# A four-layer graph network on one core: sums over edges kept in SBUF by rank instead of stored and gathered back

## The chip, the core and the metric

The kernel runs on one core of a Trainium2 chip. The time is the device time of one launch in microseconds; the profile of one execution gives the rows that this text reads. TensorE is PE (its weight loads are PEld), VectorE is DVE, ScalarE is ACT, GpSimd is POOL, SyncE is SP.

## The reference, cut to what matters

6250 nodes with 128 features, 100000 edges sorted by their target `dst`. Four layers follow each other, each with a sum over the edges of a node, a residual and a layer norm:

```
def reference(x, src, dst, edge_attr_64, edge_weight, ...):
    x = layernorm(x + segment_sum(edge_weight[:, None] * x[src], dst))            # L0
    x = layernorm(x + gatv2(x, src, dst))             # L1: softmax over the edges of a node
    # L2: message = relu(relu([x[src], x[dst], edge_attr] @ W1 + b1) @ W2 + b2)
    #     agg = segment_sum(message, dst); layernorm(x + relu(agg @ Wn + bn)), scaled
    x = layernorm(x + message_layer(x, src, dst, edge_attr_64))
    # L3: nsum = segment_sum(x[src], dst); h = nsum / max(degree, 1)
    #     three channels from x @ w_self, h @ w_neigh, x @ w_id, mixed with gates per node
    return layernorm(x + channel_mix(x, src, dst))
```

## The kernel before

The edges are cut into 784 tiles of 128, taken four at a time: 196 **quads**. The nodes are cut into 49 blocks of 128, taken seven at a time: 7 **batches**. A layer is a **sweep** over the quads, then a **node phase** over the batches. `sweep(engine, stages, span, beside)` writes a loop for one engine: at step q it runs each stage in the order of the list, on quad q + lead. A stage waits on semaphores; an engine works in the order of its list, so a stage that waits holds up all behind it.

In a sweep POOL gathers the rows of the quad's sources, 128 at a time (line 442), into a ring of seven quads. ACT copies the indices (`srcq`, line 796), one quad for each that has been summed: the ring moves on only as sums are done (`partial_done`). Since the edges are sorted, the 128 edges of a tile go to few nodes: each edge has a **slot** within its tile. DVE makes for each quad a one-hot of the slots (layer 0: times the edge weight). PE, in `sum_partials`, takes the one-hot as weights and the rows as the moving operand and writes one partial sum per slot into a PSUM bank; ACT, in `put_partials` (line 783), copies the bank and stores 256 KB per quad into a table `partial` in DRAM. In layer 0, PE also counts the edges per node in a second accumulation (`count`), from two one-hots of DVE (`hist_one_hots`), that is, of the high and low parts of `dst`.

A node whose edges span tiles has several partial sums. After the sweep, `chain` gathers the last rows of the tiles (`tail_i`, line 454), PE adds them through a small matrix (`chain_sums`), and POOL adds them to the table (`head_i`, line 473). In the node phase, POOL gathers a row of the table for each node (line 484), seven times 128 per batch, and the layer's own work follows: in layer 0 two layer norms and the projections for layer 1; in layer 2 the product with `wn_s`, the update and two norms; in layer 3 the product with `w_n`, the gates and the last norm.

In layer 0 PE's stages are the sum and the count, both of quad q. DVE's stages are the one-hots and the count's one-hots, both of quad q, each waiting only for a free buffer of its ring (`partial_done` and `hist_done` of earlier quads). Layer 1 has scores, a maximum and weighing between the gather and the sum, layer 2 two matrix products, layer 3 nothing.

Of the kernel before, what the change touches and what calls it, by code (L numbers as in the profile page):

```python
# [43 lines left out]
P = 128  # L44
# [27 lines left out]
SLOT, WEIGHT, FIRST, HI, LO = range(5)  # L72
# [3 lines left out]
def gnn_program(nc, x, src_e, dst_t, prev_t, next_t, dst_e, last_row, weight_e, rel_t,  # L76
# [4 lines left out]
    with ExitStack() as ctx:  # L81
# [10 lines left out]
        part_d = [dram(f"partial{l}", (PROWS, ROWW if l == 1 else D)) for l in range(4)]  # L92
# [4 lines left out]
        rank0_d = dram("first_rank", (NT, 1), I32)  # L97

# [10 lines left out]
        rec = sb("rec", [P, NT, 5])  # L109
# [3 lines left out]
        chain_buf = sb("chain_buf", [P, CH * (CH + 1) // 2, TP])  # L113
        chain_m = chain_buf[0:TP]
        penc = sb("penc", [HEADS, 2, NT])
        node_row = sb("node_row", [P, NB + BT], I32)
        node_xr = sb("node_xr", [P, NB], I32)
        rdeg = sb("rdeg", [P, NB])
        rank0 = sb("rank0", [1, NT], I32)
# [27 lines left out]
        crec = sb("crec", [P, 2, TQ, 5])  # L147
# [4 lines left out]
        hist_b = chain_buf[:].rearrange("p c e -> p (c e)").bitcast(BF16)  # L152
# [8 lines left out]
        part_s = sb("part_s", [P, 2, TQ, ROWW])  # L161
# [4 lines left out]
        agg = sb("agg", [P, BT, ROWW])  # L166
# [14 lines left out]
        nwt = sb("nwt", [P, BT])  # L181
# [3 lines left out]
        histi = sb("histi", [NB, 2, P], I32)  # L185
        htot = sb("htot", [NB, 2])
# [17 lines left out]
        lrow_i, lrow = nview(h7, TP, I32)[:, 0:NT], nview(ht7, TP)[:, 0:NT]  # L204
# [15 lines left out]
        def part_ps(l, q, t):  # L220

            if l == 1:
                return bank[4 + t // 2][:, (t % 2) * ROWW:(t % 2 + 1) * ROWW]
            return partial_bank(l, q)[:, t * D:(t + 1) * D]
# [6 lines left out]
        pool_step = sem("pool_step")  # L231
# [21 lines left out]
        update_read, rel_cleared = sem("update_read"), sem("rel_cleared")  # L253
# [3 lines left out]
        mix_done, mix_copied, square_ready, mix_read, exp_wanted, exp_ready = (  # L257
            sem(n) for n in ("mix_done", "mix_copied", "square_ready", "mix_read", "exp_wanted", "exp_ready"))
# [33 lines left out]
        assert NIT // 2 == NBAT  # L292
# [5 lines left out]
        def states(b):  # L298
            return xa[:, bass.ds(b * BT, BT), :]

# [14 lines left out]
        def _(sp):  # L315
# [4 lines left out]
            sp.dma_start(lrow_i, bcast(last_row, TP)).then_inc(tables_in, 16)  # L320
# [35 lines left out]
            for l in range(4):  # L356
                w = part_d[l].shape[1]
                sp.dma_start(part_d[l][EPAD:, :].rearrange("(p r) f -> p r f", p=P),
                             zeros[:, 0:w].unsqueeze(1).broadcast_to([P, 7, w])).then_inc(zeroed, 16)
# [3 lines left out]
            sp.wait_ge(rows_saved, 16 * (2 + 2 * CH))  # L363

# [19 lines left out]
            store_node_rows(xl_d, 0)  # L384
# [5 lines left out]
            with sp.Fori(0, NBAT) as b:  # L390
                sp.wait_ge(state_ready, b + 1)
                sp.dma_start(x3_d[bass.ds(b * (BT * P), BT * P), :].rearrange("(j k) f -> k j f", k=P),
                             x7[:]).then_inc(state_stored, 16)
            with sp.Fori(0, NBAT) as b:
                sp.wait_ge(out_ready, b + 1)
                sp.dma_start(out[bass.ds(b * (BT * P), BT * P), :].rearrange("(j k) f -> k j f", k=P),
                             x7[:]).then_inc(out_stored, 16)
# [3 lines left out]
            for r in range(2):  # L401
                sp.wait_ge(partial_stored[r], 16 + 16 * 4 * NQ // 2)
# [3 lines left out]
        def _(pool):  # L406
# [40 lines left out]
            def chain(l):  # L447

                w = part_d[l].shape[1]
# [3 lines left out]
                def rows_in(buf, idx, c, of, done):  # L453
                    pool.indirect_dma_start(buf[:, c, 0:w], None, of,
                                            bass.IndirectOffsetOnAxis(idx[:, c:c + 1].bitcast(U32), 0)).then_inc(done, 16)

                for r in range(2):
                    pool.wait_ge(partial_stored[r], 16 + 16 * ((NQ // 2) * l + early // TQ // 2))
                for c in range(CH - 1):
                    rows_in(tails, tail_i, c, part_d[l][0:early * P, :], tails_in)  # L460
                for r in range(2):
                    pool.wait_ge(partial_stored[r], 16 + 16 * (l + 1) * NQ // 2)
                if l == 0:
                    pool.wait_ge(zeroed, 16 * 6)
                rows_in(tails, tail_i, CH - 1, part_d[l], last_tails_in)
                if l == 1:
                    for c in range(CH):
                        rows_in(heads, head_i, c, part_d[l], heads_in)
                    pool.wait_ge(chain_dve, 6)
                for c in range(CH):  # L470
                    if l != 1 and c in (0, 4):
                        pool.wait_ge(chain_dve, {0: 1, 2: 7, 3: 9}[l] + c // 4)
                    pool.indirect_dma_start(part_d[l], bass.IndirectOffsetOnAxis(head_i[:, c:c + 1].bitcast(U32), 0),
                                            heads[:, c, 0:w], None, **({} if l == 1 else {"compute_op": ALU.add})
                                            ).then_inc(chain_out, 16)
                pool.wait_ge(chain_out, 16 * CH * (l + 1))

            def node_rows_in(l, b):

                w = part_d[l].shape[1]  # L480
                pool.wait_ge(node_idx_ready, NBAT * l + b + 1)
# [1174 lines left out]
```

## Time and profile before

| | us |
|---|---|
| time, median of 3 runs (5987.33, 6009.83, 6009.88) | 6009.83 |
| the profiled execution, its own time | 6003.45 |
| its span in the trace | 6001.7 |
| PE busy | 3212.3 |
| POOL busy | 3382.5 |
| DVE busy | 2214.6 |
| ACT busy | 1117.7 |

The granted clock of PE is 0.692 of full speed on average. In the span, the sweep of layer 0 lies about from 10 to 1163, its node phase to 1389, layer 1 to 3092, the sweep of layer 2 to 4470 and its node phase to 4655, the sweep of layer 3 to 5796. Busy times are read against these stretches; the average over the span hides that each has another limit. "issue" as a releaser means that the engine waited for nothing that the profile shows.

### The profile page before, as it was taken

The page shows a single profiled execution, that of the slowest core. Times are in us where ns is not written, and L with a number is a line of the kernel's source. Part 1 is how long each engine was busy: PE and PEld are TensorE (multiplying, and loading weights), DVE is VectorE, ACT ScalarE, POOL GpSimd, SP SyncE. Part 2 cuts the span into 40 slices and gives each one's busy share as a digit, 9 for nine tenths or more (in the row PEclk, how much of TensorE's full clock was granted, in tenths as well). Part 3 has the DMA queues.
Part 4 walks back from the last instruction along what each step waited for, and adds up shares of the span by engine and source line. Part 5 has one row for each costly group of instructions (what it writes and reads, how often), then busy time and mean ns, then how long its engine had stood idle before and what let it go on. Part 6 is the DMA issues. An engine that isn't in the chain of part 4 may idle for free.

```text
span 6001.7 us, 76059 instructions
## 1 busy us (share of the span) xinstructions
PE 3212.3 (54%) x18493; PEld 2841.2 (47%) x18493; DVE 2214.6 (37%) x6640; ACT 1117.7 (19%) x3073; POOL 3382.5 (56%) x3514
## 2 busy tenths in 40 slices
PE   3344333325777777777336667767773444433344
PEld 2233323324666666666326666666673333322333
DVE  5344334443545555555432223323235111111117
ACT  1111111111222222222111111111123111111114
POOL 6666666555555555555465555555543666666662
PEclk7666656666777677777568888888885555655566
DMA  5453333313555555555136555555551333333331
GB/s 122 115 163 91 88 85 88 84 49 106 134 131 132 132 135 132 131 132 129 50 88 155 148 147 150 151 147 149 148 130 47 85 92 84 93 89 89 90 79 37
DMA packets 899701, 663.99 MB, mean 111 GB/s; under 512 B 109871, under 2 KB 829405, under 8 KB 899566
## 3 DMA queue, kind: packets, MB, share of 16 engines
q10 hardware_dynamic: 495632, 295.95, 18.2%
q0 software_dynamic: 113792, 229.18, 16.2%
q1 hardware_dynamic: 290142, 137.51, 8.2%
q14 instruction: 106, 0.87, 0.0%
q8 instruction: 29, 0.48, 0.0%
HBM read 414.27 MB, written 247.94 MB: 110 GB/s over the span
## 4 chain that ended last, share of the span: by engine, by line
another core or an unknown queue 31%; issue 21%; PE 17%; DVE 11%; ACTq 5%; ACT 5%; POOL 4%; DVEq 3%; DMA 2%; SPq 0%; POOLq 0%
PE bank L523 15%; ACTq L787 2%; ACT part_s L783 2%; PE bank L528 2%; POOL g L442 1%; DVE quads L1121 1%; ACTq L807 1%; ACT part_s L780 1%; DVEq L1117 1%; POOL agg L484 1%; DVE chain_buf L1134 1%; DVE msg L1426 1%; DVE quads L1124 1%; ACTq L810 1%
## 5 line engine op out<-in xcount | busy, mean ns | idle before, releaser
L523 PE MATMUL bank<-g,quads 128*128 128x128 f32 x3136 | 687.7, 374 | 1038.1 <-issue 738.2
L442 POOL DMA_INDIRECT g<-xl,srcq x784 | 756.1, 964 | 702.4 <-ACT srcq L796 482.1
L523 PEld LDWEIGHTS bank<-g,quads 128*128 128x128 f32 x3136 | 595.9, 275 | 1112.0 <-issue 1032.1
L442 POOL DMA_INDIRECT g<-a_src,srcq x784 | 758.4, 967 | 617.0 <-ACT srcq L796 375.2
L442 POOL DMA_INDIRECT g<-x,srcq x784 | 749.8, 956 | 431.6 <-issue 235.8
L442 POOL DMA_INDIRECT g<-in_x,srcq x784 | 744.9, 950 | 413.9 <-issue 236.8
L523 PE MATMUL bank<-quads,work 128*128 128x128 f32 x3136 | 735.2, 328 | 0.1
L528 PE MATMUL bank<-ident,g 128*128 128x128 f32 x1568 | 522.6, 333 | 357.4 <-DVE quads L1142 238.0
L523 PE MATMUL bank<-msg,quads 128*128 128x144 f32 (+1 forms) x3136 | 564.8, 333 | 251.5 <-DVE msg L1429 150.1
L523 PEld LDWEIGHTS bank<-quads,work 128*128 128x128 f32 x3136 | 622.9, 246 | 0.0
L523 PEld LDWEIGHTS bank<-msg,quads 128*128 128x128 f32 x3136 | 489.9, 230 | 277.0 <-issue 262.9
L796 ACT COPY srcq<-srct 128x4 int32 (+1 forms) x784 | 149.7, 191 | 2037.0 <-remote 1434.5
L1426 DVE TENSOR_TENSOR msg<-bank,b_b 128x512 f32<-128x512 f32 x196 | 135.6, 692 | 951.2 <-remote 501.9
L528 PEld LDWEIGHTS bank<-ident,g 128*128 128x128 f32 x1568 | 286.4, 183 | 363.0 <-issue 342.6
L1121 DVE TENSOR_SCALAR quads<-bank,crec 128x128 f32<-128x128 f32 x784 | 267.8, 404 | 483.9 <-remote 426.3
L1109 DVE TENSOR_TENSOR quads<-bank,rec 128x512 f32<-128x512 f32 x392 | 258.1, 683 | 429.6 <-remote 294.3
L783 ACT COPY part_s<-bank 128x512 f32<-128x512 f32 x588 | 343.8, 585 | 329.9 <-remote 178.0
L523 PE MATMUL bank<-w_s,quads 128*128 128x128 f32 x1568 | 271.2, 327 | 181.8 <-ACT quads L897 145.7
L523 PEld LDWEIGHTS bank<-w_s,quads 128*128 128x128 f32 x1568 | 238.0, 232 | 207.7 <-ACT quads L897 151.8
L523 PE MATMUL bank<-work,w1c 128*128 128x128 f32 x1568 | 327.2, 293 | 0.0
L897 ACT ACTIVATE quads<-bank,b1c 128x512 f32<-128x512 f32 x196 | 134.7, 687 | 875.6 <-remote 512.0
L484 POOL DMA_INDIRECT agg<-partial,nidx x196 | 194.5, 992 | 169.2 <-DVE nidx L1194 105.4
(302 smaller groups left out, 4455.3 us busy)
## 6 DMA issues: line engine op xcount, KB each, us to landing
partial<-part_s ACTq DMA_DIRECT2D x588, 256.0 KB
partial<-part_s ACTq DMA_DIRECT2D x196, 288.0 KB
work<-local_rank ACTq DMA_DIRECT2D x392, 128.0 KB
work<-xr_by_rank SPq DMA_DIRECT2D x784, 64.0 KB
work<-b_by_rank SPq DMA_DIRECT2D x784, 64.0 KB
work<-in_rel_t ACTq DMA_DIRECT2D x196, 128.0 KB
g<-in_x,srcq POOLq DMA_INDIRECT x784
g<-xl,srcq POOLq DMA_INDIRECT x784
```

The lines of the kernel that those rows point to most:

```text
L442: pool.indirect_dma_start(g[:, s * TQ + t, :], None, table, bass.IndirectOffsetOnAxis(srcq[:, s * TQ + t:s * TQ + t + 1].bitcast(U32), 0), ...
L484: pool.indirect_dma_start(agg[:, r, 0:w], None, part_d[l], bass.IndirectOffsetOnAxis(nidx[:, r:r + 1].bitcast(U32), 0)).then_inc(node_rows ...
L523: return nc.tensor.matmul(to, lhsT, rhs, start=start, stop=stop, skip_group_check=True)
L528: return nc.tensor.matmul(to, src, ident[0:k, 0:k], start=True, stop=stop, is_transpose=True, skip_group_check=True)
L780: last = nc.scalar.copy(part_s[:, r, 2 * h:2 * h + 2, :], bank[4 + h][:, 0:2 * w].rearrange("p (t f) -> p t f", f=w))
L783: last = nc.scalar.copy(part_s[:, r, :, 0:w], partial_bank(l, q)[:, :].rearrange("p (t f) -> p t f", f=w))
L787: act.dma_start(part_d[l][bass.ds(i * QE, QE), :].rearrange("(t s) f -> s t f", s=P), part_s[:, r, :, 0:w]).then_inc(partial_stored[r], 16)
L796: nc.scalar.copy(srcq[:, s * TQ:(s + 1) * TQ], srct[:, bass.ds(i * TQ + RING * TQ, TQ)]).then_inc(src_idx_ready, 1)
L897: nc.scalar.activation(hid[:, r, :], bank[r][:, :], ACT.Relu, bias=b1c[:, 0:1]).then_inc(hidden_ready, 1)
L1109: v.tensor_tensor(onehot[:, to], *every_tile(P, i, SLOT), ALU.is_equal).then_inc(onehot_ready, 1)
L1121: last = v.tensor_scalar(onehot[:, to, t, :], iota_ps, crec[:, r, t, SLOT:SLOT + 1], crec[:, r, t, WEIGHT:WEIGHT + 1], ALU.is_equal, ALU.mult)
L1426: v.tensor_tensor(to, bank[2 + r][:, :].rearrange("p (t f) -> p t f", f=D), b2_b[:].unsqueeze(1).broadcast_to([P, TQ, D]), ALU.add)
```

## The change

In layers 0, 2 and 3 each edge's place is now its **rank**: the number of its target among the nodes that have edges, counted from the first rank of its quad (`LRANK`). `acc` holds in SBUF one column of 128 features for every rank. Per quad, PE zeroes a whole bank with a product over 512 columns, then multiplies the rows (as weights) with the one-hot of ranks (moving), each tile into the bank at a column offset that it loads into registers (`offs`); DVE adds the bank to `acc` at the first rank of the quad (`rank0`). No copy, no store, no chain, no gather for these layers; layer 1 keeps all of them.

```
-            sweep(pe, [(sum_partials(0, gathered_rhs, None), 0), (count, 0)], 2)
+            sweep(pe, [(sum_ranks(0, gathered_rows, None), 0), (count, HIST_LEAD)], 2, tables_on_pe)
-            sweep(dve, [(one_hots(0), 0), (hist_one_hots, 0)], 2)
+            sweep(dve, [(accumulate(0), 0), (weighted_ranks, 5), (hist_one_hots, HIST_LEAD)], 2, tables)
-            sweep(act, [(refill(partial_done, FILLS), 0), (put_partials(0), 0)], 2)
+            sweep(act, [(refill(partial_done, FILLS), 0)], 2)
-            sweep(dve, [(messages, 1), (transposed_one_hots(2, TQ + 2), 3), (equal_slots(2), 2)])
+            sweep(dve, [(messages, 1), (transposed_one_hots(2, TQ + 2), 3), (equal_slots(2), 2), (accumulate(2), 0)])
-            sweep(dve, [(equal_slots(3), 0)], 2, own_gate)
+            sweep(dve, [(accumulate(3), 0), (equal_slots(3), 5)], 2, own_gate)
+PARTIAL_BANKS = {0: (4, 5, 6, 0), 2: (4, 6), 3: (4, 6, 5, 2)}
+HIST_LEAD = 7
...
+            def sum_ranks(l, rows_of, rows_ready):
+                def stage(n, q):
+                    i, r = n * QB + q, q % ONEHOT_RING[l]
+                    at, to = NQ * l + i, partial_bank(l, q)
+                    off = loaded_values(mybir.EngineType.PE, offs, i * TQ, TQ, QE - P)
+                    pe.wait_ge(partial_copied, FILLS + at + 1 - len(PARTIAL_BANKS[l]))
+                    mm(to[:, :], zeros[0:1, 0:P // 2].bitcast(BF16), ones_b[0:1, :].unsqueeze(1).broadcast_to([1, TQ, P]),
+                       stop=False)
+                    pe.wait_ge(onehot_ready, at + 1)
...
+                    for t in range(TQ):
+                        last = mm(to[:, bass.ds(off[t], P)], rows_of(q, t), onehot[:, r, t, :], start=False, stop=t == TQ - 1)
+                    last.then_inc(partial_done, 1)
+                return stage
...
+            def accumulate(l):
+                def stage(n, q):
+                    i = n * QB + q
+                    first = loaded_values(mybir.EngineType.DVE, rank0, i * TQ, 1, NPAD)[0]
+                    window = acc[:, bass.ds(first, QE)]
+                    dve.drain()
+                    dve.wait_ge(partial_done, FILLS + NQ * l + i + 1)
+                    v.tensor_tensor(window, partial_bank(l, q)[:, :], window, ALU.add).then_inc(partial_copied, 1)
+                return stage
...
+            def weighted_ranks(n, q):
+                i, to = n * QB + q, q % ONEHOT_RING[0]
+                dve.wait_ge(partial_done, FILLS + i + 1 - ONEHOT_RING[0])
+                v.tensor_tensor(onehot[:, to], *every_tile(P, i, LRANK), ALU.is_equal)
+                dve.drain()
+                v.tensor_tensor(onehot[:, to], onehot[:, to], of_tiles(rec, P, i, WEIGHT), ALU.mult).then_inc(onehot_ready, 1)
```

In a node phase, SP loads for each of the batch's seven blocks a window of 128 columns of `acc` from the block's first rank (`load_blocks`, transfers within SBUF) and the ranks of its nodes; a one-hot of these is made by DVE in layer 0 and by POOL in layers 2 and 3 (there also times the reciprocal degree). PE flips the windows (layer 0) or multiplies them by `wn_s` or `w_n` as they are, ACT copies the result, and PE picks each node's row with the one-hot (`select_sums`):

```
+                for r in range(BT):
+                    sp.dma_start(wins[:, at % 2, r, :], acc[:, bass.ds(first[r], P)]).then_inc(block_in[at % 2], 16)
...
+                for r in range(BT):
+                    to = bank[2 + r // 4][:, (r % 4) * D:(r % 4 + 1) * D]
+                    last = mm(to, sel[:, at % 2, r, :], rows[:, at % 2, r, :], stop=bias_row is None)
```

Layer 0's node phase also makes the statistics of its two norms at once, the tables that depend on the count are made in the last turn of its sweep (`tables`, `tables_on_pe`), and the matrices for layer 1's chain are built after that node phase. The sweep of layer 0 is where the order of work changes most. On PE, one quad of it was (the rows are line, kind, what is written, from what, and the semaphores waited for; `g` are gathered rows, `quads` one-hots, `chain_buf` the count's one-hots):

```order
L563 REGISTER_ALU [waits gathered1,onehot_ready]
L523 MATMUL bank<-g,quads 128x128 [waits partial_copied]
L523 MATMUL bank<-g,quads 128x128 x3
L523 MATMUL bank<-chain_buf 49x128 [waits hist_ready]
L523 MATMUL bank<-chain_buf 49x128 x3
L558 REGISTER_ALU
```

and is now, with the count's one-hots in `work`:

```order
L324 TENSOR_LOAD offs
L656 REGISTER_ALU
L608 MATMUL bank<-ones_b,zeros 128x512 [waits partial_copied]
L659 REGISTER_ALU
L608 ISA [waits gathered1,onehot_ready]
L608 MATMUL bank<-quads,g 128x128
L608 ISA
...
L608 MATMUL bank<-quads,g 128x128
L675 REGISTER_ALU
L608 MATMUL bank<-work 49x128 [waits hist_ready]
L608 MATMUL bank<-work 49x128 x3
```

A register load, the zeroing and four address instructions have come in ahead of and between the four products of a quad (two of the four stand in the piece left out with their instructions), and the count behind them is now that of the quad seven further on. On DVE, one quad of the same sweep was:

```order
L1116 REGISTER_ALU
L1116 COPY crec<-rec 128x20
L1118 REGISTER_ALU
L1121 TENSOR_SCALAR quads<-bank,crec 128x128 [waits partial_done]
L1121 TENSOR_SCALAR quads<-bank,crec 128x128 x3
L1133 ISA [waits hist_done]
L1133 TENSOR_TENSOR chain_buf<-bank,rec 128x196
L1134 ISA
L1134 TENSOR_TENSOR chain_buf<-bank,rec 128x512
```

and is now:

```order
L324 TENSOR_LOAD rank
L1299 REGISTER_ALU
L1300 ISA [waits partial_done]
L1300 TENSOR_TENSOR acc<-bank,acc 128x512
L1315 ISA [waits partial_done]
L1315 TENSOR_TENSOR quads<-bank,rec 128x512
L1317 ISA
L1317 TENSOR_TENSOR quads<-quads,rec 128x512
L1334 ISA [waits hist_done]
L1334 TENSOR_TENSOR work<-bank,hilo 128x196
L1335 ISA
L1335 TENSOR_TENSOR work<-bank,hilo 128x512
```

The wait at line 1300 is for the sum of the same quad; it stands ahead of the one-hots of the quad five further on and of the count's one-hots of the quad seven further on. Four 128-wide operations that compared and weighted at once have become two of 512.

## Rows read from the trace of the kernel before

**Rows 1.** stretches: busy us and instructions of PE, PEld, DVE, ACT, POOL; clock; DMA; GB/s

```profile
10.00:1163.00 1153.00, 446.64 (x2353) 350.40 (x2353) 480.09 (x1421) 138.96 (x384) 744.47 (x784) 0.63 0.40 106
...
1389.00:3092.00 1703.00, 1126.46 (x6293) 1021.36 (x6293) 831.36 (x3004) 365.28 (x1237) 878.51 (x903) 0.69 0.47 121
3092.00:4470.00 1378.00, 942.90 (x6824) 905.66 (x6824) 404.37 (x759) 249.44 (x566) 760.39 (x787) 0.87 0.57 147
...
4655.00:5796.00 1141.00, 457.30 (x1805) 365.27 (x1805) 178.48 (x330) 191.53 (x503) 750.67 (x786) 0.58 0.34 89
```

**Rows 2.** gathers of layers 0, 2, 3 by line: busy us, mean ns, idle before and releaser

```profile
L442 POOL DMA_INDIRECT g<-a_src,srcq x784 | 758.4, 967 | 617.0 <-ACT srcq L796 375.2 <-issue 241.8
...
L442 POOL DMA_INDIRECT g<-x,srcq x784 | 749.8, 956 | 431.6 <-issue 235.8 <-ACT srcq L796 153.9 <-DMA x<-x 41.8
L442 POOL DMA_INDIRECT g<-in_x,srcq x784 | 744.9, 950 | 413.9 <-issue 236.8 <-ACT srcq L796 171.7 <-ACT srcq L771 5.4
```

**Rows 3.** timeline at the start of layer 0's sweep: start us, us, engine, line, operands, count

```profile
42.11 0.35 DVE L1133 TENSOR_TENSOR chain_buf<-bank,rec 128x196 bf16<-128x196 f32 x1
42.38 0.68 DVE L1134 TENSOR_TENSOR chain_buf<-bank,rec 128x512 bf16<-128x512 f32 x1
...
42.44 2.07 PE L523 MATMUL bank<-g,quads 128*128 128x128 f32 x8 [1.63 <-DVE quads L1121]
...
44.44 0.62 PE L523 MATMUL bank<-chain_buf 128*49 128x128 bf16 x4
...
49.75 0.23 SPq L345 DMA_DIRECT2D rank<-first_rank  x1
```

**Rows 4.** timeline in the middle of layer 0's sweep

```profile
607.75 0.29 PEld L523 LDWEIGHTS bank<-g,quads 128*128 128x128 f32 x1 [2.00 <-issue]
...
609.14 0.37 PE L523 MATMUL bank<-g,quads 128*128 128x128 f32 x1 [2.53 <-issue]
...
620.30 0.94 POOL L442 DMA_INDIRECT g<-in_x,srcq  x1 [0.30 <-issue]
...
624.63 0.55 PE L523 MATMUL bank<-g,quads 128*128 128x128 f32 x1 [0.36 <-issue]
...
625.80 0.95 POOL L442 DMA_INDIRECT g<-in_x,srcq  x1 [4.56 <-ACT srcq L796]
...
629.80 0.41 PE L523 MATMUL bank<-chain_buf 128*49 128x128 bf16 x4
...
630.14 1.16 PE L523 MATMUL bank<-g,quads 128*128 128x128 f32 x8
```

**Rows 5.** lines: a 512-wide addition of VectorE, and a bf16 product of TensorE

```profile
L1426 DVE TENSOR_TENSOR msg<-bank,b_b 128x512 f32<-128x512 f32 x196 | 135.6, 692 | 951.2 <-remote 501.9 <-PE bank L523 269.1 <-issue 180.2
...
L523 PE MATMUL bank<-bias_parts,ones_b 128*128 128x256 bf16 x98 | 31.9, 325 | 0.0
```

**Rows 6.** timeline: layer 0's last count, a node gather, first and last batch sums, layer 1's start

```profile
1174.69 0.62 PE L523 MATMUL bank<-chain_buf 128*49 128x128 bf16 x4
...
1227.29 0.94 POOL L484 DMA_INDIRECT agg<-partial,nidx  x1 [0.30 <-issue]
...
1229.98 1.09 DVE L1297 TENSOR_TENSOR y<-agg,xa 128x896 f32<-128x896 f32 x1 [24.90 <-DMA agg<-partial,nidx]
...
1354.42 1.09 DVE L1297 TENSOR_TENSOR y<-agg,xa 128x896 f32<-128x896 f32 x1 [0.84 <-issue]
...
1389.26 0.99 POOL L442 DMA_INDIRECT g<-xl,srcq  x1 [0.30 <-issue]
```

**Rows 7.** timeline: layer 2's last sums and its first node sums

```profile
4502.24 1.13 PE L523 MATMUL bank<-msg,quads 128*128 128x128 f32 x8 [1.33 <-issue]
...
4541.11 1.16 DVE L1441 SCALAR_TENSOR_TENSOR y<-bank,xa 128x512 f32<-128x512 f32 x2 [5.70 <-issue]
```

**Rows 8.** timeline: layer 3's last sums and its first neighbour means

```profile
5797.91 2.05 PE L523 MATMUL bank<-g,quads 128*128 128x128 f32 x8 [3.99 <-issue]
...
5837.82 1.09 DVE L1567 TENSOR_TENSOR h<-agg,rdeg 128x896 f32<-128x896 f32 x1 [19.78 <-DMA agg<-partial,nidx]
```

## What the change does to the time: the prediction

> **What bounds the kernel now.** I read the stretches first [rows 1], then the gathers by line [rows 2], then timelines of layer 0 [rows 3, 4, 6]. No engine is full anywhere. In the sweeps of layers 0 and 3 POOL is the steadiest: a gather takes 0.95 and 0.30 passes before the next [rows 2, 4], so four cost 5.0 us. A quad of layer 0 takes 1153/196 = 5.88, of layer 3 1141/196 = 5.82 [rows 1]; the surplus is POOL waiting for `srcq`, 171.7 and 153.9 us in all [rows 2]. The reader should see in rows 4 where it comes from. TensorE passes through a crawl: weights loaded at 607.75, their product only at 609.14, at every product, though it waits for nothing shown ("issue"). The ring of seven gathered quads fills, POOL stops at 621.24 until 625.80, TensorE is back at pace from 624.63, and then does a quad in 0.41 + 1.16 [rows 4]. One stop of 4.6 us in 171.7 is one per 5.3 quads, at 24 TensorE instructions a quad (2353 products and as many weight loads over 196) one per some 127 instructions. Per TensorE instruction of a quad POOL's wait is 0.88/24 = 0.037 us in layer 0, 1.91/70 = 0.027 in layer 2 and 0.79/18 = 0.043 in layer 3 [rows 1, 2]. So TensorE's instruction count already sets the surplus. Layer 1 (1703 us) keeps its path; I leave it out.
>
> **What is removed.** ScalarE's copies and stores of 588 quads, and the chain and the node gathers of three layers. The copies and stores lie beside POOL's gathers and end nothing, so I count them as nothing; if that cover failed they would give, not cost. Between the last sum and the first node sum stand: layer 0, 1175.3 to 1230.0, 55 us [rows 6]; layer 2, 4503.4 to 4541.1, 38 [rows 7]; layer 3, 5800.0 to 5837.8, 38 [rows 8]. In their place come one last add (0.69 [rows 5]), seven window transfers, then in layers 2 and 3 14 passes of the direct product, a copy of the rows and 14 passes of selection. A pass is 2.07/8 = 0.26 [rows 3], so 7.3 for both; a transfer and its wait take 1227.29 to 1229.98, 2.7 [rows 6]; with about 1.2 for copies and hand-offs that is 12, and I take 15. Gain: 23 in layer 2, 23 in layer 3. In layer 0 windows are flipped, projected and selected in two chains; I take 24, a gain of 31. The steady period of its batches is (1354.42 − 1229.98)/6 = 20.7 [rows 6]; one statistics pass less and no wait for gathers make it some 19, 10 more. In layer 3 a 1.09 operation a batch goes [rows 8], 5 in seven batches. Layer 0 −41 (bounds −20 and −85), layer 2 −23 (−10, −38), layer 3 −28 (−15, −45).
>
> **Layer 0's sweep: the order.** Before, VectorE made both one-hots as far ahead as their rings let it, and waited on nothing of its own quad. After, its step q is: `accumulate(q)`, which waits for TensorE's sum of q; the weighted one-hot of q+5; the count's one-hots of q+7. TensorE's step is: sum of q; count of q+7, which waits for just those one-hots; and behind the count, in order, stands the sum of q+1. So TensorE waits for all of VectorE's step, VectorE for all of TensorE's next, and the four banks give no slack because the two meet at the count each quad. The times add.
>
> VectorE: the add 0.69, the shape of the 0.692 row [rows 5]; two 512-wide operations at the same price with a drain between them, 0.68 + 0.08 + 0.60 (an operation's start overlaps its predecessor's end by about 0.08 where no drain stands: 42.11 + 0.35 against 42.38 [rows 3]); the count's two, 0.27 + 0.68 [rows 3]. From start to start 0.60 + 0.76 + 0.60 + 0.95 = 2.9. TensorE: four counts 0.62 and four f32 products 2.07 at the low clock [rows 3], 0.41 and 1.16 at the high one [rows 4]. New: a product that zeroes the bank over 512 columns; 256 columns take 0.325 [rows 5], so between 0.33 and 0.65, I take 0.45 (0.25 at the high clock). And a register load of four values, which no row shows: above an issue with one address, 0.23 [rows 3], and below an instruction of the crawl, 0.7 (half of 609.14 − 607.75 [rows 4]); I take 0.35. TensorE's part: 3.5 low, 2.2 high. With 0.1 for two hand-offs a quad is **6.5 at the low clock, 5.2 at the high**. Before, 196 quads would have 527 us of products all low and 308 all high; 446.6 [rows 1] is 63% low. At that mix: 6.0.
>
> On the register load the Trainium skill ("DMA: Bandwidth & Descriptors", Latency and other measured facts) gives a `tensor_load` a floor of about 0.6 us; by it the sum would rise by 0.25 × 195 = 49 us. No row here shows that price.
>
> To the 6.0 comes the crawl. A quad gains 9 instructions (one load, two for the zeroing, four addresses, two register rows): 33, one crawl per 127/33 = 3.9 quads. With the order above the ring is full all the time, so a crawl can no longer hide in it; but POOL stops sooner, and the crawl of rows 4 ended 3.4 us after POOL stopped. A crawled quad then costs between 5.5 (little more than that) and 8 us (a quad's gathers and the 3), instead of 3.5: +2.0 to +4.5 in 3.9 quads, 0.5 to 1.2 a quad. I take 0.5, the end nearest the one stop seen: **6.5**.
>
> The first sum ends at 44.5 before (42.44 + 2.07 [rows 3]). After, VectorE first waits for the ranks loaded at 49.75 [rows 3], landing about 2.7 later, forms the offsets (1), then seven pairs of count one-hots (0.95 each) and five weighted ones (1.36 each), 13.5; with TensorE's 3.5 the first sum ends at 70. 195 × 6.5 = 1268, and 5 for tables made in the last turn: the end is 1343 instead of 1175.3, **+167** (6.0: +70; 7.2: +304; 5.3: −67).
>
> **The sweeps of layers 2 and 3.** There the adds stand beside sums that may run two or four banks ahead, and one-hots two or five ahead: no such meeting. VectorE's add hides under gathers. The 9 instructions do not: at 0.027 to 0.043 us each and 196 quads, 50 to 75. I take 50 in layer 2, its own ratio, and 60 in layer 3, between the ratios (bounds 0 and 90 for layer 2, whose sums wait mostly for messages, 15 and 75 for layer 3). The Trainium skill ("Runtime: NRT & Kernel Launch", Instruction fetch mechanics) says instructions are streamed ahead by the sequencer's own queue and that crossing a block is mostly hidden. The crawl at 607.75 to 624.63, with "issue" as its only cause, does not look hidden, so I give that rule one rival below.
>
> **Sum**, against the profiled execution's 6003.45 us (span 6001.7; the median of three is 6009.8, so 0.1% above it): 167 − 41 + 50 − 23 + 60 − 28 = +185, 6188 us.
>
> **Rivals.** (a) *The crawl comes on top in full*: 7.2 a quad in layer 0, the upper ends in the others: 304 − 41 + 90 − 23 + 75 − 28 = +377, 6380. For it: the ring gives no cover; against: POOL's stop ends the crawl in rows 4. (b) *Added instructions cost nothing*, only the order does: 6.0, and no surcharge in layers 2 and 3: 70 − 41 − 23 − 28 = −22, 5981. The fetch rule of the Trainium skill, named above, would have it so. For it: POOL stopping within each quad; against: rows 2 and 4. (c) *The order does not bind, and the kernel gets faster*: with the clock high in most quads, period 5.3, just above POOL's 5.0, and half the surcharge: −67 − 41 − 51 + 55 = −104, 5900. For it: TensorE's busy share rises with the zeroing, and rows 1 have 0.87 where it is busiest; against: 0.63 in this very sweep, and waiting on VectorE each quad. The turn comes at a period of 5.55: below it the kernel is faster even with the full surcharge, below 6.1 without one.
>
> **How the numbers follow.** Forecast 0.44, (a) 0.18, (b) 0.14, (c) 0.20, and 0.04 for something that cancels. A measurement of this kernel tells about 0.5% from no change. The forecast and (a) are slower: 0.62. (b) lies 0.4% below before: 0.08 of it within and 0.06 faster; with (c), faster 0.26, same 0.12. The range reaches to (c) and to (a), half of each outside: 5885 to 6380. The forecast alone, with its bounds, is 6060 to 6300.
>
> **What would show it.** In the sweep of layer 0, a period near 6.5 with the add beginning as the fourth product ends, and the count's products beginning as VectorE's 512-wide count one-hot ends, each quad: the order is right. If VectorE runs its count one-hots before the sum is done, it is wrong. Crawls every four quads and POOL's waits up in layers 2 and 3 show the surcharge; POOL's waits as before there refute it. The first node sums within 15 to 24 us of the last sum show the gains. I am wrong if TensorE's part is at the high clock, or if the zeroing and the load run under VectorE's step.

## The result: slower by 4.2%, and the profile after

The changed kernel takes 6262.75 us (median of 8 runs), the kernel before 6009.68 in the same runs: a ratio of 1.0422, with a 95% interval from 1.0405 to 1.0439. Its profiled execution has a span of 6240.5 us against 6001.7, so 239 us more. The forecast was +185 on the span and 6188 us; direction and range held, but the 239 are put together otherwise than forecast.

The stretches of the kernel after, in the columns of [rows 1] (stretch and length; busy us and instructions of PE, PEld, DVE, ACT, POOL; granted clock, DMA share, GB/s). They are the sweep of layer 0, its node phase, layer 1, the sweep and node phase of layer 2, and those of layer 3:

```profile
76.00:1310.00 1234.00, 614.86 (x2518) 436.45 (x2518) 559.57 (x1003) 37.66 (x195) 716.36 (x756) 0.95 0.20 51
1310.00:1470.00 160.00, 75.43 (x345) 58.85 (x343) 52.95 (x223) 48.39 (x121) 48.21 (x49) 0.67 0.26 77
1470.00:3162.00 1692.00, 1143.61 (x6293) 1035.85 (x6293) 844.35 (x3042) 366.68 (x1237) 879.58 (x903) 0.69 0.46 122
3162.00:4598.00 1436.00, 1073.62 (x7251) 975.54 (x7252) 552.70 (x979) 150.78 (x392) 761.39 (x784) 0.87 0.43 106
4598.00:4808.00 210.00, 45.52 (x249) 41.91 (x247) 80.88 (x319) 54.74 (x133) 17.89 (x8) 0.58 0.13 39
4808.00:5964.00 1156.00, 585.92 (x2008) 399.41 (x2008) 304.90 (x526) 92.02 (x314) 747.11 (x784) 0.55 0.18 45
5964.00:6240.00 276.00, 87.82 (x343) 68.19 (x343) 113.48 (x286) 81.25 (x155) 32.21 (x14) 0.66 0.14 41
```

The ends of the sweeps, and one thing ahead of the first, in the timeline of the kernel after (start, length, engine, line, operands, count):

```profile
52.54 5.71 DVE L1278 MEMSET acc<- 128x6784 f32 x1 [1.40 <-issue]
...
1308.16 2.08 PE L608 MATMUL bank<-quads,g 128*128 128x128 f32 x8
...
4597.14 1.15 PE L608 MATMUL bank<-quads,msg 128*128 128x128 f32 x8 [1.15 <-DVE msg L1680]
...
5963.72 0.69 DVE L1300 TENSOR_TENSOR acc<-bank,acc 128x512 f32 x1 [1.80 <-PE bank L608]
```

Taken between the last sums, and set against [rows 3, 6 to 8], the span divides like this. Layer 0's last sum ends at 1310.2 (before 1174.8), layer 1's first gather is at 1470.2 (1389.3), layer 2's first at 3162.2 (3092.0), its last sum ends at 4598.3 (4503.4), layer 3's first gather is at 4807.8 (4654.8), its last sum ends at 5963.6 (5800.0):

| us | forecast | measured |
|---|---|---|
| up to layer 0's last sum | +167 | +135 |
| layer 0's node phase | −41 | −54 |
| layer 1 | 0 | −11 |
| layer 2's sweep | +50 | +25 |
| layer 2's node phase | −23 | +58 |
| layer 3's sweep | +60 | +11 |
| layer 3's node phase | −28 | +75 |
| sum | +185 | +239 |

**Layer 0's sweep.** The timeline of one quad in the middle of it:

```profile
599.40 0.69 DVE L1300 TENSOR_TENSOR acc<-bank,acc 128x512 f32 x1 [3.36 <-issue]
...
600.39 0.94 POOL L514 DMA_INDIRECT g<-in_x,srcq  x1 [1.68 <-ACT srcq L960]
...
601.74 0.68 DVE L1335 TENSOR_TENSOR work<-bank,hilo 128x512 bf16<-128x512 f32 x1
...
602.48 0.62 PE L608 MATMUL bank<-work 128*49 128x128 bf16 x4 [3.21 <-DVE work L1335]
...
603.03 0.60 PE L608 MATMUL bank<-ones_b,zeros 1*128 1x512 bf16 x1
...
603.56 2.08 PE L608 MATMUL bank<-quads,g 128*128 128x128 f32 x8
...
605.78 0.69 DVE L1300 TENSOR_TENSOR acc<-bank,acc 128x512 f32 x1 [3.36 <-issue]
```

The reader should follow it round. The add of a quad starts at 599.40; the one-hots for the count end at 602.42; the count begins at 602.48 after 3.21 us in which TensorE waited for just these one-hots; the zeroing and the products of the next quad stand behind it, and the next add begins at 605.78, when they are done, after VectorE waited 3.36. One engine always waits for the other: 3.0 + 3.4 = 6.38 us. POOL, with a full ring, waits 1.68 for its indices in nearly every quad. The median from add to add is 6.374 and the mean 6.330, the first add is at 76.0, the last at 1310.4.

**The node phases of layers 2 and 3.** In layer 2 what is waited for is this (engine, tile and line, what it waited for, us in all, times, longest), from 4599 to 4808:

```profile
POOL quads L567 <- DMA work<-node_local_rank: 176.1, 7, 40.2
...
DVE y L1691 <- PE bank L608: 112.4, 6, 22.4
```

POOL's one-hot L567 needs `node_local_rank`, which is loaded with the windows. When SyncE issues that load the timeline shows:

```profile
4648.32 0.38 SPq L450 DMA_DIRECT2D x<-x  x1
4651.34 4.37 SPq L405 DMA_DIRECT2D g<-acc  x7
...
4659.29 3.35 PE L608 MATMUL bank<-wn_s,g 128*128 128x128 f32 x14 [27.02 <-DMA work<-node_local_rank]
...
4665.85 1.16 DVE L1691 SCALAR_TENSOR_TENSOR y<-bank,xa 128x512 f32<-128x512 f32 x2 [21.43 <-PE bank L608]
...
4682.19 0.37 SPq L450 DMA_DIRECT2D x<-x  x1
...
4684.72 4.36 SPq L405 DMA_DIRECT2D g<-acc  x7
```

A store of a batch's states (L450) is issued at 4648.32, and only then the windows of a later batch (L405); TensorE's product with them starts 8 us after that, the node sums follow, and the next store is at 4682.19, with the next windows behind it. 33.9 us a batch. The queue is written so:

```
            for b in range(NBAT):
                if b + 2 < NBAT:
                    load_blocks(NBAT + b + 2)
                sp.wait_ge(state_ready, b + 1)
                sp.dma_start(x3_d[...], x7[:])
```

The windows of batch b + 3 stand behind the store of batch b, and TensorE multiplies those of b + 3 before it selects the sums of b + 2. The store of b + 1 depends on these through the order of VectorE's work, which has the first norm of b + 2 (L1691 and what follows) ahead of the second norm of b + 1. So load, product, selection, norm, store and the next load are one ring. In layer 3 it is the same, with the degrees (L457) in it too, 39.9 us from store to store:

```profile
6036.43 0.40 SPq L468 DMA_DIRECT2D out_x<-x  x1
6036.88 0.56 SPq L457 DMA_DIRECT2D msg<-reciprocal_degree  x1
6040.24 4.39 SPq L405 DMA_DIRECT2D g<-acc  x7
...
6076.36 0.39 SPq L468 DMA_DIRECT2D out_x<-x  x1
```

### The profile page after: what moved, and what is told of

Read it like the earlier page. It is cut to its first block, busy times and chain, and to the rows that moved or that the text cites. A ratio compares the mean times of both kernels' runs of the same rounds, so it can differ in the third digit from the quotient of the medians.

```text
span 6240.5 us, 79651 instructions
## 1 busy us (share of the span) xinstructions
PE 3639.5 (58%) x19067; PEld 3025.6 (48%) x19068; DVE 2550.2 (41%) x6455; ACT 833.6 (13%) x2555; POOL 3234.0 (52%) x3346
## 4 chain that ended last, share of the span: by engine, by line
another core or an unknown queue 27%; issue 23%; PE 16%; DVEq 10%; DVE 10%; ACTq 4%; ACT 3%; SPq 2%; POOL 2%; DMA 2%; POOLq 0%
PE bank L608 15%; DVEq L1316 3%; DVEq L1298 2%; DVEq L324 2%; PE bank L613 1%; ACTq L971 1%; SPq L405 1%; ACT acc L948 1%; DVE acc L1300 1%; ACTq L977 1%; DMA work<-node_local_rank 1%; POOL g L514 1%; ACTq L952 1%; ACTq L974 1%
## 5 line engine op out<-in xcount | busy, mean ns | idle before, releaser
L1300 DVE TENSOR_TENSOR acc<-bank,acc 128x512 f32 x588 | 407.0, 692 | 1507.5 <-issue 727.6
L608 PE MATMUL bank<-quads,g 128*128 128x128 f32 x3136 | 802.7, 425 | 318.0 <-issue 209.1
L608 PEld LDWEIGHTS bank<-quads,g 128*128 128x128 f32 x3136 | 677.9, 313 | 494.0 <-issue 493.8
L608 PE MATMUL bank<-quads,work 128*128 128x128 f32 x3136 | 757.7, 336 | 1.5 <-issue 1.5
L613 PE MATMUL bank<-ident,g 128*128 128x128 f32 x1617 | 548.2, 344 | 355.8 <-DVE quads L1343 191.1
L608 PE MATMUL bank<-work 128*49 128x128 bf16 x784 | 122.0, 310 | 617.2 <-DVE work L1335 614.1
L608 PE MATMUL bank<-ones_b,zeros 1*128 1x512 bf16 x588 | 301.3, 512 | 185.9 <-issue 94.9
L608 PEld LDWEIGHTS bank<-work 128*49 128x49 bf16 x784 | 72.9, 146 | 674.8 <-DVE work L1335 669.7
L608 PE MATMUL bank<-msg,quads 128*128 128x144 f32 x1568 | 316.2, 357 | 2.7 <-ACT acc L948 0.9
L608 PE MATMUL bank<-quads,msg 128*128 128x128 f32 x1568 | 245.0, 303 | 119.2 <-DVE msg L1680 102.3
```

The source lines that it names most:

```text
L608: return nc.tensor.matmul(to, lhsT, rhs, start=start, stop=stop, skip_group_check=True)
L613: return nc.tensor.matmul(to, src, ident[0:k, 0:k], start=True, stop=stop, is_transpose=True, skip_group_check=True)
L1300: v.tensor_tensor(window, partial_bank(l, q)[:, :], window, ALU.add).then_inc(partial_copied, 1)
```

## The experiments

All times of the runs are set against the kernel before in the same call, since between calls that kernel itself stood at 5904, 5991, 5891 and 5904 us. For the stages I take two measures from each trace: a sweep from the start of a layer's first gather to that of its last, a node phase from there to the next layer's first gather (in layer 3 to the end of the span). The rows of the table come from different calls: one-hots first, loads three ahead and the two without the load from the first of these four, changed again, degrees ahead, all orders and added work from the second, the pauses from the third, the breaks from the fourth. Layer 1's sweep, untouched in both, took 1420.7 us in one-hots first and 1448.0 in changed again, so a difference of 2% between rows of different calls shows nothing:

| us | layer 0's sweep, phase | layer 2's phase | layer 3's sweep, phase |
|---|---|---|---|
| before | 1152.5, 227.0 | 188.6 | 1138.6, 208.2 |
| after | 1277.0, 182.0 | 240.8 | 1142.1, 290.6 |
| changed again | 1282.6, 182.2 | 241.3 | 1142.3, 286.4 |
| one-hots first | 1171.6, 172.9 | 241.6 | 1130.9, 292.3 |
| loads three ahead | 1274.2, 182.0 | 182.6 | 1133.4, 262.5 |
| no register load | 1269.6, 184.2 | 242.7 | 1133.4, 289.3 |
| no load, no zeroing | 1182.9, 175.1 | 246.1 | 1130.7, 289.1 |
| degrees ahead too | 1282.5, 184.0 | 178.0 | 1140.2, 198.7 |
| all orders | 1186.8, 152.1 | 178.1 | 1141.0, 197.1 |
| added work twice | 1282.8, 181.7 | 244.6 | 1149.4, 290.9 |
| pause each quad | 1172.1, 152.7 | 179.9 | 1777.5, 184.5 |
| pause, four of fourteen | 1171.9, 149.6 | 182.7 | 1239.1, 184.0 |
| breaks, four of fourteen | 1174.0, 141.3 | 176.0 | 1140.7, 183.9 |
| breaks each quad inside | 1177.3, 148.3 | 158.0 | 1135.8, 184.6 |

### The changed kernel again

> The changed kernel unaltered, beside the others on one chip, since chips differ: the kernel before was at 6010 us on the one and at 5904 on the other. All theories: 1.042 of the kernel before.

6234.09 us, 1.0407 (1.0389 to 1.0424) of the kernel before. It stands for "the changed kernel" in its call.

### One-hots first

```
-            sweep(dve, [(accumulate(0), 0), (weighted_ranks, 5), (hist_one_hots, HIST_LEAD)], 2, tables)
+            sweep(dve, [(weighted_ranks, 5), (hist_one_hots, HIST_LEAD), (accumulate(0), 0)], 2, tables)
```

> The changed kernel (6263 us) with VectorE's three stages of layer 0 in another order: both one-hots first, the add of the quad's own sum last. Theory: the add held back the one-hots that the count, and behind it the next sum, waits for; with them first VectorE's 3.0 and TensorE's 3.4 us of a quad lie beside each other, POOL is the pace again, and the sweep runs at 5.9 a quad as before instead of 6.33: 6263 - 0.45 x 195 = 6175 us. Rival one, the crawl follows the number of TensorE's instructions: 33 a quad make 6.26, 6250 us. Rival two, TensorE's own part or POOL's gathers bound and the order does not matter: 6263 us, period 6.3.

6064.68 us, 1.0277 (1.0246 to 1.0308); expected were 6175/6010 = 1.0275. The timeline of its layer 0, in a stretch where TensorE is at pace:

```profile
618.21 0.68 DVE L1315 TENSOR_TENSOR quads<-bank,rec 128x512 f32<-128x512 f32 x1
...
618.56 2.08 PE L608 MATMUL bank<-quads,g 128*128 128x128 f32 x8
...
620.68 0.62 PE L608 MATMUL bank<-work 128*49 128x128 bf16 x4
...
620.82 0.69 DVE L1300 TENSOR_TENSOR acc<-bank,acc 128x512 f32 x1 [0.20 <-PE bank L608]
...
621.24 0.60 PE L608 MATMUL bank<-ones_b,zeros 1*128 1x512 bf16 x1
```

The products of a quad (618.56, 2.08 long) now lie beside VectorE's one-hots, the count follows without a wait, and so does the next zeroing: 3.2 us from add to add (the median), where the changed kernel had 6.374. The mean is 5.76, since halts are back: over this sweep POOL waits 176.3 us for its indices, as before the change. They look like this:

```profile
595.68 2.08 PE L608 MATMUL bank<-quads,g 128*128 128x128 f32 x8
...
611.18 0.69 DVE L1300 TENSOR_TENSOR acc<-bank,acc 128x512 f32 x1 [9.69 <-remote]
```

The sum whose products end at 597.76 by their row is added at 611.18, after 9.69 us in which VectorE waited and for which the profile names no releaser ("remote"); TensorE's next count then waits for VectorE's one-hots. The profile models the ends of products, so it does not tell whether the products or only the news of them came late. The order was the loss in layer 0; that TensorE has 33 instructions a quad was not.

### Loads three ahead

```
-            for b in range(2):
+            for b in range(3):
                 load_blocks(NBAT + b)
             for b in range(NBAT):
-                if b + 2 < NBAT:
-                    load_blocks(NBAT + b + 2)
+                if b + 3 < NBAT:
+                    load_blocks(NBAT + b + 3)
```

and the same in layer 3.

> The changed kernel with SyncE's window loads of layers 2 and 3 issued three batches ahead instead of two, so that a load no longer stands behind the store of the batch three earlier. Theory: in these node phases load, windows' product, selection, norm, store and the next load stand in one chain, 34 us a batch in layer 2 and 39 in layer 3; loads ahead break it and the batches come at 14 to 18 and 21 to 24 us: layer 2's phase from 241 to about 175, layer 3's from 291 to about 195, 6263 - 160 = 6100 us (6070 to 6140). Rival: the loads themselves, or POOL's one-hots at 2.5 us, are slow: both phases within 15 us of what they are, 6250 us.

6079.9 us, 1.0306 (1.0284 to 1.0329), where 6100/6010 = 1.015 was expected. Layer 2 is as the theory had it (182.6), layer 3 (262.5 for 195) is not. Its timeline shows the remaining link:

```profile
5890.82 0.40 SPq L469 DMA_DIRECT2D out_x<-x  x1
5891.27 0.56 SPq L457 DMA_DIRECT2D msg<-reciprocal_degree  x1
...
5896.03 2.52 POOL L575 TENSOR_SCALAR quads<-work,iota_col 128x896 f32<-128x896 bf16 x1 [29.50 <-DMA msg<-reciprocal_degree]
```

The degrees' load (L457) still stands behind the store (L469), and POOL waited 29.5 us for it.

### Degrees ahead too

```
             load_degrees(0)
+            load_blocks(2 * NBAT + 2)
+            load_degrees(1)
             for b in range(NBAT):
-                if b + 1 < NBAT:
-                    load_degrees(b + 1)
+                if b + 2 < NBAT:
+                    load_degrees(b + 2)
```

> The changed kernel with window loads three batches ahead in layers 2 and 3, and layer 3's load of the reciprocal degrees, of which the next run's loads left one behind each store, two ahead. Theory: layer 3's node phase kept its chain through that load, so only 28 us of it went; now batches come at 21 to 24 us as before, the phase falls from 291 to about 200 and the time by 58 in layer 2 and 90 in layer 3: 0.976 of the changed kernel. Rival: layer 3 is bound by POOL's two passes, 4.6 us, and the loads' own time: as with window loads alone, 0.986 of the changed kernel.

6091.55 us, 1.0169 (1.0147 to 1.0192); against the changed kernel of the call 0.977, expected 0.976. Both phases are now shorter than before the change, so it was not POOL's passes or the loads' own time that held them at 241 and 286 us, but the place in SyncE's queue.

### No register load, and no zeroing either

```
-                    off = loaded_values(mybir.EngineType.PE, offs, i * TQ, TQ, QE - P)
+                    off = [t * P for t in range(TQ)] if l == 0 else loaded_values(...)
```

The second run also drops the zeroing product in layer 0 and lets each product start its quarter of the bank. Both leave layer 0's sums at the wrong ranks.

> The changed kernel in which TensorE's sums of layer 0 go to fixed quarters of the bank, with no register load (the sums of layer 0 then stand at the wrong ranks). Theory from the trace after, where a zeroing starts 0.55 us after the count starts, as the count's 0.62 allows: the load is hidden under the products ahead of it, period 6.33 stays, 6263 us. The prediction's price of 0.35 for it: period 6.0, 6195 us. A price of 0.6: 6146 us.

> As the run without the register load, and layer 0's sums start their quarters of the bank themselves, with no zeroing ahead (sums at the wrong ranks). Theory: the zeroing is wholly on the path while the two engines alternate, 0.53 us from its start to the next product's: period 6.38 - 0.53 = 5.85 and 6160 us. If the two engines did not alternate: 6263 us, since the zeroing would lie in TensorE's idle time.

6170.81 and 6088.49 us, one run each. A quad of the first and one of the second, from add to add:

```profile
604.82 0.69 DVE L1300 TENSOR_TENSOR acc<-bank,acc 128x512 f32 x1 [3.36 <-issue]
...
611.20 0.69 DVE L1300 TENSOR_TENSOR acc<-bank,acc 128x512 f32 x1 [3.36 <-issue]
```

```profile
606.40 0.69 DVE L1302 TENSOR_TENSOR acc<-bank,acc 128x512 f32 x1 [2.83 <-issue]
...
612.24 0.69 DVE L1302 TENSOR_TENSOR acc<-bank,acc 128x512 f32 x1 [2.83 <-PE bank L608]
```

Without the load 611.20 − 604.82 = 6.38, the median 6.374 as in the changed kernel (the mean 6.295 for 6.330): the load costs next to nothing there, so it must be done beside the products ahead. Without the zeroing too 612.24 − 606.40 = 5.84, the median 5.843 (5.85 expected): 0.53 us a quad lie on the path.

### Added work twice

```
+                    if l == 3:
+                        loaded_values(mybir.EngineType.PE, offs, i * TQ, TQ, QE - P)
+                        for t in range(TQ):
+                            mm(to[:, t * P:(t + 1) * P], zeros[0:1, 0:P // 2].bitcast(BF16), ones_b[0:1, :], start=False, stop=False)
```

> The changed kernel with TensorE's added instructions in the sweep of layer 3 doubled: a second register load and four more zeroing products of 128 columns per quad, nothing else. By the prediction's surcharge, 0.027 to 0.043 us an instruction, the sweep of layer 3 grows by 60 us or more. Theory after the result, where 9 instructions more a quad left that sweep at 1142 against 1139 us: POOL's stop comes with a full ring however many instructions TensorE has, and the sweep stays within 10 us.

6248.79 us in one run. Layer 3's sweep is 7 us longer than that of the changed kernel in the same call, not 60. The surcharge per instruction is refuted for this layer; layer 2, where the sweep grew by 25 us, was not tried in this way.

### All orders

One-hots first, degrees ahead, and loads three ahead in all three layers.

> One-hots first in layer 0, loads three ahead in layers 0, 2 and 3, degrees two ahead. If the orders are the whole of what the change loses: 88 in layer 0's sweep, 58 and 90 in two node phases, and some 25 in layer 0's, whose batches come at 20.5 us behind the same chain, so 260 us less than the changed kernel, 0.958 of it and level with the kernel before or 0.5% below. If they do not add: 0.97 of the changed kernel or more.

5961.22 us: 0.956 of the changed kernel (0.958 expected) and 0.9948 (0.9931 to 0.9964) of the kernel before. This version beats both, the kernel before by 0.5%.

### What makes TensorE crawl

```
+                        if l == 3 and q in (0, 4, 7, 11):       # the other run: every q
+                            for _ in range(5):
+                                pool.memset(seg_max[:].rearrange("p s e -> p (s e)"), 0.0)
+                                pool.drain()
```

> The run with all orders mended, and in the sweep of layer 3 POOL does five small writes of a buffer nobody reads, 1.5 to 2 us, after the four gathers of every quad. What makes TensorE crawl in the sweeps? Theory one: POOL's gathers without a break; in layer 0 of the changed kernel POOL waited 1.7 us in each quad and no crawl showed. Then with the pauses no product of layer 3 waits on issue for more than 1.5 us, POOL never waits for the indices, and a quad costs 5.0 plus the pause, 6.5 to 7.0: the sweep goes from 1141 to 1275 to 1370 us. Theory two: the crawl comes at its own rate and the pause is absorbed or not: POOL's long waits for the indices remain, and the sweep lies between 1141 and 1200.

> The same with the pause after four quads of fourteen. Theory one, if a break every 14 to 18 us is enough: no crawl, a quad costs 5.0 + 0.5 = 5.5, the sweep of layer 3 falls from 1141 to about 1080 and the run by 60 us. Theory two, or breaks too far apart: long waits for the indices remain, and the sweep stays at 1141 or grows up to 1240.

6518.21 and 5971.95 us, one run each. The pauses were longer than I took them to be. In the first of the two runs:

```profile
5508.53 1.55 POOL L522 MEMSET seg_max<- 32x256 f32 x4 [1.59 <-issue]
...
5510.99 0.95 POOL L516 DMA_INDIRECT g<-x,srcq  x1 [0.91 <-ACT srcq L966]
```

POOL goes on 4.1 us later than without (a quad of 9.08 instead of 5.0): writes, a wait of 1.6 for the drain, a restart of 0.9. So its sweep is 1777.5, not up to 1370. TensorE's products wait there for gathered rows alone, 1144.9 us in the sweep, and not on "issue". Layer 3 by line, all orders first, then the run with four pauses (the idle time ahead of the gathers and of TensorE's products, and its releasers):

```profile
L516 POOL DMA_INDIRECT g<-x,srcq x773 | 738.1, 955 | 390.3 <-issue 232.0 <-ACT srcq L962 158.2
L610 PE MATMUL bank<-quads,g 128*128 128x128 f32 x1535 | 394.3, 412 | 314.1 <-issue 244.4 <-DMA g<-x,srcq 67.7 <-DVE quads L1310 1.4
```

```profile
L516 POOL DMA_INDIRECT g<-x,srcq x781 | 747.0, 956 | 272.3 <-issue 228.4 <-ACT srcq L966 43.9
...
L614 PE MATMUL bank<-quads,g 128*128 128x128 f32 x1560 | 401.8, 439 | 658.6 <-DMA g<-x,srcq 653.0 <-issue 4.7 <-DVE quads L1314 0.9
```

TensorE's waits on "issue" fall from 244.4 to 4.7 us, POOL's for the indices from 158.2 to 43.9, and these are the restarts of 0.9 behind the pauses; TensorE now waits for the gathered rows. 56 pauses of 4.1 are 230 of the 1239 us, and what is left is (1239 − 230)/195.75 = 5.15 a quad against 5.83. The sweep itself is where the second theory had it, since the pauses cost more than the crawl did; the rows say the first.

```
+                        if q in (0, 4, 7, 11):      # the other run: l in (1, 2) or q in (0, 5, 10)
+                            pool.drain()
```

> The run with all orders mended, and in every layer POOL is made to wait, after the gathers of four quads in fourteen, until its own work is done (a drain, by the last run's trace 1.5 to 1.9 us, with the restart some 2.2). Theory: a break of that kind every 18 us keeps TensorE from crawling; layers 0 and 3 then cost 5.0 + 0.6 a quad instead of 5.8 to 6.0, about 45 and 40 us less each sweep, and layers 1 and 2, where TensorE is the one that is waited for, at least as much: 5961/5991 = 0.995 of the kernel before becomes 0.97. Rival: a bare wait is too short a break, the crawls remain and the breaks add: 1.01.

> The same with the break after each quad in layers 1 and 2 and after three in fourteen in layers 0 and 3. If breaks end the crawl, layers 1 and 2 lose their 2.4 and 2.0 us a quad of POOL's waits for as far as these come from TensorE's crawl and not from its work: up to 100 to 200 us in the two sweeps beyond the last run, 0.95 of the kernel before. If TensorE's work and the chain of engines bound these layers: their sweeps stay at 1420 to 1457 and 1377 to 1399 us.

5904.85 us, 0.9996 (0.9984 to 1.0008), and 6290.99 us, 1.0653 (1.0627 to 1.0679): both missed. Layer 3 in the first of the two:

```profile
L516 POOL DMA_INDIRECT g<-x,srcq x769 | 736.4, 958 | 381.4 <-issue 308.0 <-ACT srcq L964 73.5
...
L612 PE MATMUL bank<-quads,g 128*128 128x128 f32 x1539 | 395.2, 438 | 508.1 <-DMA g<-x,srcq 497.7 <-DVE quads L1312 5.1 <-issue 4.8
L1304 DVE TENSOR_TENSOR acc<-bank,acc 128x512 f32 x191 | 132.2, 692 | 807.8 <-remote 289.6 <-issue 279.3 <-PE bank L612 238.9
```

TensorE's waits on "issue" are gone with bare drains too (4.8), but the sweep is where it was, 1140.7; in the calls at 5904 the runs without drains had 1131 to 1133, so it may have lost some 8 us. POOL's idle time, 381.4 for 390.3, has only moved: all of its waits beyond 0.31 now stand behind the 56 drains, some 3.0 us each, also those of the 73.5 that the row puts to the indices. And one part of the halts remains: VectorE's adds still wait 289.6 us with no releaser named, where all orders has 637.7. Of the 40 such waits over 1.5 us 35 end within a stop of POOL, and the stops are 15% of the sweep:

```profile
5139.49 0.69 DVE L1304 TENSOR_TENSOR acc<-bank,acc 128x512 f32 x1 [9.11 <-remote]
5139.57 0.94 POOL L516 DMA_INDIRECT g<-x,srcq  x1 [3.08 <-issue]
```

So a stop of POOL goes with the end of a halt even where the stop is not a full ring but a drain. What it is in POOL's gathers that holds the others up, no run shows. Layers 1 and 2 gained nothing that shows: 1435.6 and 1404.0 us, where all orders has 1457.5 and 1398.9 in another call.

In the second run layer 3 has three drains in fourteen quads instead of four, and the waits on "issue" are back in part:

```profile
L612 PE MATMUL bank<-quads,g 128*128 128x128 f32 x1568 | 399.6, 419 | 361.0 <-DMA g<-x,srcq 253.9 <-issue 100.0 <-DVE quads L1312 6.1
```

In its layer 2 a drain costs more, as this row shows:

```profile
3909.70 0.94 POOL L516 DMA_INDIRECT g<-a_src,srcq  x1 [4.54 <-issue]
```

4.54 of idle for 0.30, and some 4.4 in the median quad. Layer 2's sweep goes to 1755.0 us from 1404.0 in the other run of the call, layer 1's to 1485.8 from 1435.6. A break as short as the 1.68 us of the lockstep I did not find a way to make.

## Why the prediction was right in its direction and wrong in its parts

**The order in layer 0: right.** The two engines alternate as said, 6.38 at the low clock's durations for 6.5, and changing the order alone gave the loss back. Of the terms, VectorE's 2.9 was 3.0, the zeroing's 0.45 was 0.53, the register load's 0.35 was nothing. The forecast then came to 6.5 by a second road, 6.0 at a mix of two clocks plus 0.5 for the crawl: neither holds. Eight passes take 2.08 us in the quad shown, the median quad has that pace, and no crawl came. POOL pauses 1.68 in nearly every quad there; that this is the reason agrees with the pauses in layer 3 and was not tried in layer 0.

**The first sum** ended at 75.9, not 70: I left out the 5.7 us that VectorE needs to clear `acc` (the row at 52.54).

**The sweeps of layers 2 and 3: wrong step.** "The 9 instructions do not", priced at 0.027 to 0.043 us each. Measured +25 and +11 instead of +50 and +60, and doubling them in layer 3 costs 7. The price had been read off POOL's waits by a ratio over three layers. In layer 3 those waits go with POOL's own long runs of gathers, not with the count of TensorE's instructions; where layer 2's 25 us come from stays open. The Trainium skill ("Runtime: NRT & Kernel Launch", Instruction fetch mechanics), on which rival (b) leaned, has the sequencer stream instructions ahead, with the crossing of a block mostly hidden. The 7 us for the doubled instructions agree with it. The 244.4 us of TensorE's waits on "issue" in one sweep, 4.7 with POOL's pauses, agree with it only if they are no waits for instructions, and no row tells what they are for.

**The node phases of layers 2 and 3: the largest miss, and of the wrong sign.** The step was the sum over "one last add, seven window transfers" with the batches' period taken as it was: −51. I followed each operation on its own and not the queue that issues the new transfers, where the window loads came to stand behind the stores. Measured +133. Moving the loads and the degrees ahead took 63 and 88 us off the two phases and left both some 10 us below the trace of the kernel before, taken in another call, so the gain that I had summed is there, at less than half its size, once the queue lets it through.

**Rivals.** (a) is refuted: in layer 0 the crawl did not come on top, it went. (b) was nearly right about layer 3's sweep, missed layer 2's by as much as the forecast did, and was wrong about the total. (c) asked for the high clock's durations; the low ones stood. That 6262.75 lies in the range is partly luck, by errors of both signs: the surcharge of the two later sweeps was 74 us too high, layer 0's sweep 32, layer 0's node phase 13 and layer 1 11, the node phases of layers 2 and 3 184 too low. Why layer 1 came out 11 us shorter was not tried.

## What to carry to other kernels

When two engines feed each other, write down for one step which operation of each waits for which of the other, in the order of the queue: a wait put ahead of work that needs no wait makes their times add, and moving it behind that work cost nothing here. A queue that issues loads and stores in one order is an engine like the others: a load placed behind a store depends on all that the store depends on. And a price per instruction that comes from a ratio over stages is a guess until one stage is run with twice the count.

## What the runs showed of the hardware

- In long runs of gathers by POOL, TensorE came in stretches to one product per 1.4 us [rows 4], waiting on nothing but "issue". In layer 3 pauses or drains of POOL in four quads of fourteen ended these waits ("issue" 244.4 to 4.7 and 4.8 us), drains in three of fourteen only in part (100.0). VectorE's waits for a sum, with no releaser named, mostly ended within POOL's stops (35 of 40 in the run with drains). A drain on POOL was no cheap pause: 4.54 us of idle in the row of layer 2, some 3 in layer 3.
- A register load on TensorE cost next to nothing where other products stand ahead of it in its queue (a median of 6.374 with it and without).
- The granted clock reads 0.95 of the higher level, 2.4 GHz, in the sweep of layer 0 after, though eight passes take 2.08 us in the quads shown, as at the start of the kernel before [rows 3] and not 1.16 as in [rows 4]. Here the durations are those of the lower level, 1.2 GHz, and the column did not tell it.
